# Shared-expert tiles, layer norm, weight splits, stores and gathers in another order between attention and a mixture of experts

## What was changed

TensorE: step 16 has no shared tile, and its row transposes stand behind the attention output; step 17 begins with tiles 0 to 2 instead of 1 to 4; tiles 3 to 6 (before: 5 and 6) follow attention; 13 and 14 stand between the table's groups, and 15 ahead of the first row transposes. GpSimd: quarter 26 and, in step 16, the constants iota_lo and cum come behind the layer norm's scale; quarter 27, until now in step 17, and the last two additions of beta come behind the first two gathers; the wait for the shared tiles' stores stands ahead of the first scatter instead of the third gather. ScalarE: splits change places with the layer norm in steps 16 and 17, and quarter 29 is loaded by SyncE and split late, like 30 and 31. VectorE: the table's copy comes ahead of the expert numbers. SyncE: stores of shared tiles and late loads come ahead of the early rows of the output.

```diff
 SyncE
+            for k in range(B - 1):
+                store_shared(k)
+            for half in range(2):
+                sp.wait_ge(st_acc[half], 16)
+            sp.dma_start(b2_bc, ...).then_inc(ld_b2, 16)
+            for s in range(2):
+                sp.wait_ge(ga[s], 16)
+            store_shared(B - 1)
+            for q in range(QUARTERS * (EXPERTS - 1) + 1, QUARTERS * EXPERTS):
+                low_written(sp, q - 2)
+                sp.dma_start(stage_of(q % 2, q % QUARTERS), ...).then_inc(ld_last[q % QUARTERS], 16)
             early = slice(0, TAIL[ADDED_IN_DRAM].start)
             sp.wait_ge(x_beta, early.stop)
             sp.dma_start(out_t[:, early, :], X[:, early, :]).then_inc(st_x, 16)
-            for k in range(B):
...
-            for q in range(QUARTERS * EXPERTS - 2, QUARTERS * EXPERTS):
...
 GpSimd, step
-                if static and i == TILES:
-                    pool_low(pool, step_quarters(i, g, u)[0], u)
                 if not static or 1 <= i <= TILES:
                     (ve2, rs2)
...
-                if not static or i != TILES:
+                if static and i == TILES:
+                    pool.wait_ge(s_mm, 2 * TILES)
+                    pool.iota(iota_lo[:, :], ...)
+                    pool.memset(cum[:, :, :], 0.0).then_inc(c_pool, 1)
+                if not static or i <= TILES:
                     for q in step_quarters(i, g, u):
                         pool_low(pool, q, u if not static or i >= SPLIT_LEAD else q % 2)
-                if not static or i >= 2:
+                if not static or 2 <= i < TILES:
                     (X += beta)
 GpSimd, after attention
             gather(0, 0)
             gather(0, 1)
-            for v in range(2):
-                last_low(v)
-            for k in range(B):
-                pool.wait_ge(st_acc[k], 16)
+            for q in range(QUARTERS * (EXPERTS - 1) - 1, QUARTERS * (EXPERTS - 1) + 1):
+                pool_low(pool, q, q % 2)
+            pool.wait_ge(xn2_ready, TILES)
+            for t in range(TILES - 2, TILES):
+                pool.tensor_tensor(X[:, t, :], X[:, t, :], tbet[:, :], ALU.add).then_inc(x_beta, 1)
 GpSimd, mix
                 if not static or i >= 1:
                     s = 1 - u
+                    if static and i == 1:
+                        for k in range(B):
+                            pool.wait_ge(st_acc[k], 16)
                     wait(pool, y_ready, i)
 ScalarE, step
-                if static and i == TILES + 1:
-                    (splits of the step)
-                    load_last(0)
...
+                if static and i == TILES:
+                    quarters()
                 if not static or i >= 2:
                     (xn2)
...
+                if not static or i != TILES:
+                    quarters()
+                if static and i == TILES + 1:
+                    load_last(0)
 ScalarE, after attention and mix
-            load_last(1)
-                if t == 14:
-                    rows_high(0)
-                if t == 1:
-                    last_high(1)
+            rows_high(0)
-                if static and i < 2:
-                    late_high(2 + i)
+                if static and i < QUARTERS - 1:
+                    late_high(1 + i)
 VectorE, mix (and, ahead of it, the table's copy and token numbers above the expert numbers)
-                if static and i in (1, 2):
-                    q = QUARTERS * (EXPERTS - 1) + 1 + i
+                if static and 1 <= i < QUARTERS:
+                    q = QUARTERS * (EXPERTS - 1) + i
 TensorE, step
                 if static and i == TILES + 1:
-                    for t in range(1, 5):
+                    (waits of shared(0))
+                    for t in range(3):
                         shared(t)
...
-                if static and i == TILES:
-                    (waits)
-                    shared(0)
-                if not static or i >= 2:
+                if not static or (i >= 2 and i != TILES):
+                    row_transposes()
                 if not static or 1 <= i <= TILES:
                     (attention output)
+                if static and i == TILES:
+                    row_transposes()
 TensorE, after attention
-            for t in range(5, 7):
+            for t in range(3, 7):
                 shared(t)
...
             for k in range(PAIRS):
                 if k % 8 == 0:
+                    if 8 <= k <= 16:
+                        shared(12 + k // 8)
                     pe.wait_ge(oh_ready, k // 8 + 1)
                 (table matmul)
-            for t in range(13, 15):
-                shared(t)
+            shared(TILES - 1)
             pe.wait_ge(b1_ready, 1)
             pe.wait_ge(etile_ready, 1)
             pe.wait_ge(pool_lo, QUARTERS * (EXPERTS - 1))
             transpose_rows(0, 0)
-            for t in range(15, TILES):
-                shared(t)
-            pe.wait_ge(z_gelu, 3 * TPB)
+            pe.wait_ge(z_gelu, TILES - 4)
 TensorE, mix: the wait for 32 splits moves from the start of i == 3 to its end
```

More of the change, by code:

```diff
@@ L413, in _, with store_shared @@
                 sp.dma_start(cw_rows, cw).then_inc(st_cw, 16)
+            def store_shared(k):
+                tiles = slice(TPB * k, TPB * (k + 1))
+                sp.wait_ge(z_gelu, TPB * (k + 1))
+                sp.dma_start(acc_rows[:, tiles, :], XN2T[:, tiles, :]).then_inc(st_acc[k], 16)
+            for k in range(B - 1):
+                store_shared(k)
+            for half in range(2):
+                sp.wait_ge(st_acc[half], 16)
+            sp.dma_start(b2_bc, b2.rearrange("e n -> (e n)").partition_broadcast(P)
+                         .rearrange("p (e n) -> p e n", e=EXPERTS)).then_inc(ld_b2, 16)
+            for s in range(2):
[3 more added lines that the diff above has]
+                low_written(sp, q - 2)
+                sp.dma_start(stage_of(q % 2, q % QUARTERS), quarter_of(EXPERTS - 1, q % QUARTERS)
+                             ).then_inc(ld_last[q % QUARTERS], 16)
             early = slice(0, TAIL[ADDED_IN_DRAM].start)
@@ L416, in _ @@
             sp.dma_start(out_t[:, early, :], X[:, early, :]).then_inc(st_x, 16)
-            for k in range(B):
[L418 to L427, removed]
-            for q in range(QUARTERS * EXPERTS - 2, QUARTERS * EXPERTS):
-                low_written(sp, q - 2)
-                sp.dma_start(stage_of(q % 2, q % QUARTERS), quarter_of(EXPERTS - 1, q % QUARTERS)
-                             ).then_inc(ld_last[q % QUARTERS], 16)
             for s in range(2):
@@ L520, in step @@
                                        ).then_inc(rstd2_ready, 1)
-                if not static or i != TILES:
+                if static and i == TILES:
+                    pool.wait_ge(s_mm, 2 * TILES)
+                    pool.iota(iota_lo[:, :], pattern=[[1, P]], base=0, channel_multiplier=0,
+                              allow_small_or_imprecise_dtypes=True).then_inc(c_pool, 1)
+                    pool.memset(cum[:, :, :], 0.0).then_inc(c_pool, 1)
+                if not static or i <= TILES:
                     for q in step_quarters(i, g, u):
                         pool_low(pool, q, u if not static or i >= SPLIT_LEAD else q % 2)
-                if not static or i >= 2:
+                if not static or 2 <= i < TILES:
                     wait(pool, xn2_ready, i - 1)
@@ L528, in _ @@
             attention_steps(pool, step)
[L530 to L536, removed]
             pool.wait_ge(sinv_ready, 1)
@@ L679, in step @@
                 scores = not static or i < TILES
-                if static and i == TILES + 1:
-                    for q in step_quarters(i, g, u):
-                        split_high(act, q, q % 2)
-                    load_last(0)
                 if not static or 1 <= i <= TILES:
@@ L700, in step, with quarters @@
                     xT_evac(i + 1, v)
+                def quarters():
+                    for q in step_quarters(i, g, u):
+                        split_high(act, q, u if not static or i >= SPLIT_LEAD else q % 2)
+                if static and i == TILES:
+                    quarters()
                 if not static or i >= 2:
@@ L710, in step @@
                                    ).then_inc(exp_ready, 1)
-                if not static or i <= TILES:
-                    for q in step_quarters(i, g, u):
-                        split_high(act, q, u if not static or i >= SPLIT_LEAD else q % 2)
+                if not static or i != TILES:
+                    quarters()
+                if static and i == TILES + 1:
+                    load_last(0)
                 if static and i + 2 == TPB:
@@ L1002, in _ @@
                                   ).then_inc(oh_ready, 1)
[L1004 to L1009, removed]
             dve.wait_ge(tab_mm, 1)
@@ L1032, in _ @@
             token_numbers(1, 1, 0)
+            ME = [1, MTILES, EXPERTS]
+            link(dve.tensor_tensor(cmp[:, :, :], iota_m[0:1, :].unsqueeze(2).to_broadcast(ME),
```

(18 more changed lines are left out.)

## The program it belongs to

```python
x = x + tanh(g_xattn[0]) * xattn(layernorm(x), ctx, Wq, Wk, Wv, Wo, bo)   # 4x512 tokens of 256, 16 heads, 64 context rows
f = layernorm(x).reshape(2048, 256)
probs = softmax(f @ gate_W)                       # 8 experts
topk_w, topk_idx = top_k(probs, 2)
topk_w = topk_w / topk_w.sum(-1, keepdims=True)
combine = (one_hot(topk_idx, 8) * topk_w[..., None]).sum(1)
out = 0.5 * gelu(f @ shared_W + shared_b)         # the shared expert
for e in range(8):                                # hidden width 1024
    out = out + combine[:, e:e+1] * (gelu(f @ W1[e] + b1[e]) @ W2[e] + b2[e])
x = x + tanh(g_ffn[0]) * (layernorm(out) * gamma + beta)
```

## The kernel as it stood

| what | value |
|---|---|
| median of three runs | 511.36 us |
| the profiled execution's own time | 511.58 us |
| its span in the trace | 509.8 us |
| busy: PE, DVE, ACT, POOL | 87%, 68%, 60%, 51% |
| granted TensorE clock, whole span | 0.965 |
| granted clock at 176 to 186 us and 209 to 220 us | 0.83, 0.84 |
| PE busy at 176 to 186, 186 to 199, 199 to 209 us | 10.00 of 10, 11.83 of 13, 9.46 of 10 us |
| PE busy at 209 to 220, 220 to 230, 230 to 239.5 us | 8.99 of 11, 7.72 of 10, 8.74 of 9.5 us |
| PE busy at 239.5 to 260 us (steady mixture) | 20.50 of 20.5 us |

### Its profile

One profiled execution on the slowest core, in us unless ns is written; L12 is line 12 of the kernel. 1 busy time (PEld: TensorE's weight loads), 2 busy tenths in 40 slices (PEclk: granted clock), 3 DMA queues, 4 the chain that ended last, 5 costly groups with the idle time before them and its releaser, 6 DMA issues.

```text
span 509.8 us, 11023 instructions
## 1 busy us (share of the span) xinstructions
PE 444.9 (87%) x2672; PEld 284.6 (56%) x2673; DVE 347.4 (68%) x845; ACT 305.9 (60%) x695; POOL 261.2 (51%) x263
## 2 busy tenths in 40 slices
PE   4998689999999999789999999999999999999300
PEld 3777356766777665445655555555555555555100
DVE  0688778998999819457666666666666666666374
ACT  1599787777778745246555555555555555555232
POOL 4455688888889961413344444343334443342243
PEclk9999999999999999999999999999999999999855
DMA  6953234323323334652222222222222222222158
GB/s 246 371 170 123 84 97 152 124 83 105 123 87 111 116 119 120 222 186 31 44 44 33 42 40 42 42 42 42 42 41 38 36 42 42 42 42 33 23 167 162
DMA packets 38653, 47.79 MB, mean 94 GB/s; under 512 B 5409, under 2 KB 34146, under 8 KB 38498
## 3 DMA queue, kind: packets, MB, share of 16 engines
q1 hardware_dynamic: 28128, 33.89, 19.8%
q0 software_dynamic: 8864, 11.83, 14.7%
q10 hardware_dynamic: 1634, 1.75, 1.1%
HBM read 32.45 MB, written 12.91 MB: 89 GB/s over the span
## 4 chain that ended last, share of the span: by engine, by line
PE 53%; DVE 19%; ACT 7%; issue 7%; DMA 6%; POOL 5%; DVEq 1%; ACTq 0%; SPq 0%; POOLq 0%
PE PS L1394 18%; PE PS L1406 13%; PE PS L1384 8%; PE PS L1410 6%; DVE mx L888 3%; DVE rsum L912 2%; DVE AT L901 2%; PE PS L1180 2%; PE PS L1361 2%; POOL WE L303 2%; ACT stage L296 2%; POOL AT L504 2%; PE PS L1243 1%; ACT WE L648 1%; DMA stage<-L_ffn_W 1%
## 5 line engine op out<-in xcount | busy, mean ns | idle before, releaser
L764 ACT ACTIVATE AT<-PS,b1T 128x128 f32<-128x128 f32 x312 | 88.3, 365 | 94.0 <-PE PS L1384 94.0
L1394 PE MATMUL PS<-WE,R 128*128 x468 | 108.7, 382 | 0.0
L1406 PE MATMUL PS<-WE,AT 128*128 x312 | 103.7, 379 | 2.9 <-ACT AT L769 1.8
L1048 DVE SCALAR_TENSOR_TENSOR AT<-AT 128x512 f16<-128x512 f32 x78 | 54.0, 693 | 73.7 <-ACT AT L769 73.7
L584 POOL DMA_INDIRECT acc_rows<-AT,sslot x39 | 61.8, 1586 | 80.2 <-DVE AT L1082 80.2
L562 POOL DMA_INDIRECT BUF<-xn_rows,gslot x39 | 39.1, 1003 | 97.1 <-DVE gslot L1018 91.2
L1410 PE MATMUL PS<-WE,AT 128*128 x312 | 85.1, 273 | 0.4 <-DVE AT L1048 0.2
L1394 PEld LDWEIGHTS PS<-WE,R 128*128 128x128 f16 x468 | 46.0, 99 | 48.1 <-issue 2.2
L303 POOL TENSOR_TENSOR WE<-stage,WE 128x1024 f16<-128x1024 f32 (+1 forms) x30 | 63.7, 2131 | 11.1 <-ACT stage L296 10.7
L1065 DVE COPY AT<-PS 128x512 f32<-128x512 f32 x78 | 50.1, 682 | 3.5 <-PE PS L1394 3.2
L769 ACT ACTIVATE AT<-AT 128x512 f16<-128x512 f32 x78 | 49.1, 629 | 2.5
(11 more groups left out here) (173 smaller groups left out, 759.3 us busy)
## 6 DMA issues: line engine op xcount, KB each, us to landing
stage<-L_ffn_W SPq DMA_DIRECT2D x30, 512.0 KB, 3.4
X<-x SPq DMA_DIRECT2D x4, 512.0 KB, 12.7
xn_rows<-BUF SPq DMA_DIRECT2D x16, 128.0 KB, 1.8
XR<-BUF SPq DMA_DIRECT2D x16, 128.0 KB, 2.0
acc_rows<-XR SPq DMA_DIRECT2D x4, 512.0 KB, 6.0
AT<-acc_rows SPq DMA_DIRECT2D x3, 512.0 KB, 5.5
out<-X SPq DMA_DIRECT2D x1, 1280.0 KB, 6.1
WE<-L_xattn_Wk SPq DMA_DIRECT2D x2, 512.0 KB, 6.9
```

What stands on the lines that cost most here:

```text
L764: m = act.activation(g32[:, j, :], PS[:, 2 + h, P * (j % 4):P * (j % 4 + 1)], ACT.Gelu, bias=b1T[:, bass.ds(e * HC + j, 1)], scale=1 / W_S ...
L1048: dve.scalar_tensor_tensor(g16[:, 1, part, :].rearrange("p j n -> p (j n)"), g32[:, part, :].rearrange("p j n -> p (j n)"), H_SCALE, g16[: ...
L1394: m = pe.matmul(PS[:, h, :], xsT16[:, a, c, :], wp, start=(n == 0 and a == HIGH), stop=(n == 3))
L1406: pe.matmul(PS[:, 4, :].rearrange("p (a n) -> p a n", a=2), g16[:, HIGH, j, :], w, start=(j == 0), stop=False, skip_group_check=True)
```

## Timing with the edit

Run time went up by 1.6%.

| what | before | after |
|---|---|---|
| median of the runs | 511.17 us | 526.57 us |
| ratio after to before | | 1.0157 (1.0127 to 1.0186) |
| the profiled execution's own time | 511.58 us | 519.41 us |
| its span | 509.8 us | 517.6 us |
| granted TensorE clock, whole span | 0.965 | 0.954 |

The changed kernel is 1.57% slower, 8 us, where 2 us were forecast.

A forecast was written before the change was run, and what follows sets the result against it. TensorE was taken to bound the stretch from attention's end to the steady mixture; 0.4 + 2.9 - 0.6 + 1.4 - 0.8 - 1.8 + 1.0 = +2.5 us gave a forecast of 513.5 us, between 509.5 and 517.

The forecast's parts named there:

- The third gather's gain: Among the first mixture tiles: the third gather no longer waits 5.6 us for the last store, giving TensorE back 1.8 us.
- The sixteenth shared tile: Between first row transposes and first hidden matmul: this tile leaves the path, giving back 0.8 us.
- Two shared tiles between the table's matmul groups: At the table matmuls: two shared tiles between their groups delay the table, less half a microsecond of idle time: +2.9 us.
- the earlier copy: At the table: its copy ahead of the expert numbers gives back 0.6 us.
- the rank matmul: After attention: seven shared tiles precede it either way, so it comes at about 195, not 194.6 us: +0.4.
- The split of quarter 27 behind the gathers: Ahead of TensorE's first row transposes: the 28th split, on GpSimd behind both gathers, makes them start later: +1.4 us.
- The late split: Among the first mixture tiles: one more quarter split by ScalarE and VectorE costs about 1 us.

## Looking back

### Why the prediction was wrong

The forecast was 513.5 us, between 509.5 and 517, that is 2 us slower (its terms add up to 2.5); the change made the kernel 8 us slower (1.57%). The direction and most terms were right. The step that failed is the first mixture tiles. There the sum gave back 1.6 us (0.8 for a shared tile that leaves the path and 1.8 for the third gather, less 1.0 for a late split); from the first to the sixth tile's row transposes the profiles show 33.0 us before and 36.6 after, a loss of 3.5. The sum held no term for the output store that now collides with a gather, the largest cause of this loss, and none for TensorE's clock.

**The main cause that was missed: the output store beside the fourth gather.** The change lets SyncE store the early rows of the output (1,280 KB) behind the late weight loads instead of ahead of the mixture. It is then issued within 0.12 us of the fourth mixture tile's gather. The gather took 5.95 us, where the gathers of this stretch take 3.0 in the median, TensorE waited 1.76 us for its rows, and the following matmuls ran at the lower clock level, 1.2 us more. The forecast listed the moved store nowhere. In the profiles of five kernels that issue the store there, the changed one among them, the third tile's row transposes stand 9.1 to 9.2 us ahead of the fourth's; in four kernels with the store put back ahead of the mixture, 7.2 to 7.3: 1.9 us, in every profile. In these four, which differ in other parts too, the first tile's transposes stand 31.7 to 32.6 us ahead of the sixth's: 0.4 to 1.3 us less than before, where 1.6 less were forecast. On the end time the size is less sure. With the old order of attention's last steps put back the kernel took 1.015 times the time before; with the store put back as well it took 1.0079: 3.6 us for the store, with an interval of about 1.3 to 5.9, while the plain means of the runs kept, 518.4 and 516.3 us, differ by 2.0. The Trainium skill says in "DMA: Bandwidth & Descriptors", section "Issuing engines are not separate DMA queues", that DMAs started by different engines end up on the same 16 DMA engines and interleave; the trace agrees, with 5.95 us for GpSimd's gather beside SyncE's store.

**The third gather's gain was right and was taken back at once.** It was to start without waiting for the last shared store, for 1.8 us. It did: between the second and the third tile's row transposes the changed kernel won back 1.9 us. But the fourth gather then had less time in hand, 4.2 us (issue at 230.89, TensorE there at 235.1) where it had 6.0 before, and one tile later 2.3 us were lost, 1.9 of them to the store.

**The sixteenth shared tile: half.** Taken out from between the first row transposes and the first hidden matmul it was to give 0.8 us. That stretch went from 2.28 to 1.88 us, 0.4, because TensorE then waited there for VectorE (1.23 us).

**Two shared tiles between the table's matmul groups: right.** The forecast was 2.9 us less 0.6 for the earlier copy. That order alone, put into the kernel before and without the earlier copy, cost 0.48%, 2.5 us (0.8 to 4.1), and its table came 2.3 us later behind the rank matmul. In the changed kernel the table came 1.5 us later (15.2 us behind the rank matmul, 13.7 before), where 2.3 were forecast.

**The split of quarter 27 behind the gathers: right.** The forecast was 1.4 us. The first row transposes stood 4.80 us behind the first gather's issue and waited for the split; with the split moved away they stood 3.12 us behind it: 1.7 us. Two runs of that kernel ended 2 to 4 us below the changed kernel's, more than the 1.7, and two runs do not size it.

**The late split was right, the rank matmul partly by luck.** The third late quarter split was to cost about 1 us and cost 1.2, and 1.0 to 1.4 in the nine profiles that have it. The rank matmul was forecast at about 195 us and stood at 194.98, but three things met there: attention ended 1.2 us later in that profile, for a reason outside the change; a stretch of lower clock at 176 to 186 us, worth 1.7 us, is in the profile before and not in the one after (20.2 us from attention's last transposes to the rank matmul, 18.5 in the kernel with the old order of attention's last steps put back, at a granted clock of 1.00); and the new order of these steps cost 0.8 us, not 0.4 (19.3 us, also at 1.00).

**The clock was not in the sum.** Every term took TensorE's work at 2.4 GHz. The wait ahead of the first transposes grew from 2.0 to 4.7 us, and the first tile's matmuls then ran at the 1.2 GHz level throughout: from the first hidden matmul to the second tile's transposes 5.1 us, where it took 3.9 before. With the 1.2 us behind the fourth gather that is 2.4 us which no term held. A further 2.2 us of the two profiles' difference of 7.8 are lower clock at 56 to 60 us (1.2) and at the very end (0.95), in code that is the same in both kernels. Three other kernels with the change's parts in them lack the first fall, four lack the second, and the kernel before with the table's order alone has a fall at 53 to 60 us; neither is put down to the change.

**What stays open.** The two measured parts, 2.0 to 3.6 and 2.5 us, make 4.5 to 6.1 of 8.0 us. The rest fits the split (1.7) and the late quarter (1.2) less the third gather (1.9), plus the clock, but it was read from the traces and not measured by itself: four kernels that were to measure it ran shared tiles at the lower clock level and came out slower than the changed kernel (the table's order put back alone; the store, the split and the table's order put back, once with and once without the old order of attention's last steps; and that old order with the split put back). One of these falls has a wait that was seen to come before it (a split on GpSimd beside VectorE's comparisons made TensorE wait 2.53 us for the routing, and the clock fell behind that wait). In the other three the clock fell between 182 and 193 us, among shared tiles, with no wait of TensorE over 0.6 us in the five microseconds ahead of it; why was not settled.

### What to carry to other kernels

A store that is moved off one queue's path lands beside something: look at what is in flight when it will be issued, above all small gathers with little time in hand. Work that one engine does in order between the groups of a matmul whose result starts a gather delays that gather by most of its length, here 2.3 of 3.4 us for two shared tiles, however much it seems to fill idle gaps. A wait of TensorE can cost more than its length: the 4.7 us ahead of the first mixture tile cost 1.2 us of lower clock behind it, and the wait beside the store 1.3 to 1.5 us in three profiles and nothing in two. So read the granted clock of the stretch that follows before a term is sized. Where two profiles are compared, first set aside the lower clock in code that the change leaves alone, here 2.2 of 7.8 us.

### What the runs showed of the hardware

Once at the 1.2 GHz level, TensorE could stay there through the shared tiles, busy all the time: 40.00 of 40 us at a granted clock of 0.50 in the profiled run of the kernel with the early output stored first. A shared tile took 3.15 us there and 1.69 at 2.4 GHz. In that kernel the clock came back only among the mixture's matmuls:

```profile
190.00:230.00 40.00, 40.00 (x123) 23.09 (x122) 15.84 (x45) 8.12 (x19) 2.56 (x6) 0.50 0.33 103
242.00:260.00 18.00, 16.74 (x94) 9.02 (x93) 12.10 (x27) 12.71 (x34) 5.47 (x4) 1.00 0.25 54
```

Both windows are of that kernel: us; busy time and instructions of PE, PEld, DVE, ACT and POOL; granted clock; DMA share; GB/s. It is no rule of the shared tiles: in the kernel with the output store, the split and the table's order all put back the clock came back at about 203 us, behind the rank matmuls, and the shared tiles that followed ran at 1.00.

VectorE and GpSimd got in each other's way: a comparison of two SBUF operands took 2.24 us beside a 2.13 us split on GpSimd, and 0.29 us alone. The Trainium skill says in "SBUF — State Buffer", section "SBUF: two separate sides", that a VectorE operation with two SBUF inputs and a GpSimd operation that reads SBUF share a port pair, which the one that starts first holds for its whole instruction, so that the other fully blocks; the trace agrees, since the split started 0.03 us ahead of the comparison, and the comparison ended 0.14 us behind the split.
